# One relational graph layer: dropping the raw rows of x, and 116 row buffers instead of 20

## The chip, the core and the metric

The kernel runs on one NeuronCore of one Trainium2 chip. The metric is the device time of one execution in microseconds (us). The engines are named as in the profile: PE (TensorE; PEld is its weight load), DVE (VectorE), ACT (ScalarE), POOL (GpSimd) and SP (SyncE, which here only issues DMAs).

## What is computed

```python
h = jnp.maximum(_layernorm(x, axis=-1), 0.0)          # x: 12500 x 256, float32
hx = jnp.einsum('ni,rio->rno', h, weight)             # 8 relations, 256 -> 256
msg = hx[edge_type, src]                              # 212500 edges
agg = jax.ops.segment_sum(msg, dst, num_segments=12500)   # dst is sorted
out = x + agg * 0.5**0.5 + h_bias + (h @ loop_weight) * 0.5**0.5
```

## The kernel before

The product with the weights is moved behind the sum over edges: for each node and each relation the rows h[src] of its edges are summed first, and the sums are multiplied by the 8 weights afterwards.

**Setup.** x is read in 12 groups of 128 x 8 rows and one last group of 106 x 2 rows. For each group DVE takes the row statistics (`statistics`, `scales`), ACT normalises into PSUM and casts to float16, DVE forms the rounding remainder (`split`), and ACT's queue stores both float16 halves into a table in HBM, `h_table`, 1 KB a row (`store_group`). ACT's program issues the store of group i-1 behind the cast of group i, and that cast first waits until the store of group i-2 has landed. Three buffers hold groups of x; SP refills one when ACT has normalised it. All of it shares DMA with the lists of edges (`src`, `dst`, types), which SP loads too. Between its groups DVE also prepares the edges' slots and tests whether the graph fits the fast path (`unfit`); for these inputs it does, and the `Else` branches never run.

**Raw rows.** While the table is being made, POOL gathers the rows of x itself for 96 of the 1661 chunks of 128 edges (the last one of each of the first 96 steps, `is_raw`) straight into `raw`, 96 KB a partition, and these chunks are normalised later: statistics on DVE (`raw_statistics`), scaling on ACT (`scale_raw`), eight at a time.

**Main part.** 98 steps of 17 chunks, one step for each tile of 128 nodes. For each of the other 1565 chunks POOL issues one indirect DMA that gathers 128 table rows (`gather`, L390) into one of NB = 20 row buffers, each with its own semaphore. Every fourth gather first waits until PE has summed the chunks whose buffers it overwrites. DVE makes a one-hot matrix of the chunk (L715), PE multiplies it with the gathered rows in four float16 matmuls (L948), and DVE adds the result to a ring of five node tiles at a run-time offset (L789). A raw chunk has its own float32 one-hot and two float32 matmuls (L939) in that place. Between the chunks PE does the products of an older tile with the 8 weights and the loop weight (L897, L902) by a fixed plan (`products_at`), which packs them closer in the last steps (`END_TILES`); DVE adds x and the bias, and ACT's queue stores the tile. The last tile's products (L890) come after all chunks.

The order on each engine is its program's order. POOL does nothing but gathers after its first 2 us: raw ones first, then the gates `s_tab` (table landed), `s_flag` and `s_slot`, then the table's. The lists of destinations and types lie in the memory of the row buffers until the slots are made, which is why `s_slot` stands there.

Of the kernel before, what the change touches and what calls it, by code (L numbers as in the profile page):

```python
# [4 lines left out]
def relational_graph_layer(nc, x, src, dst, etype, weight, h_bias, loop_weight, out, edge_chunks):  # L5
# [24 lines left out]
    NB = 20  # L30
# [14 lines left out]
    RAW_GROUPS = 12  # L45
    RAW = RAW_GROUPS * G
# [24 lines left out]
    with ctx:  # L71
# [10 lines left out]
        raw = sb("raw", [P, RAW, D], fp32)  # L82
# [21 lines left out]
        raw_onehot = sb("raw_onehot", [P, P], fp32)  # L104
# [24 lines left out]

        slot = base_i[:, :].bitcast(fp32)  # L130
        key = rel.bitcast(fp32)
        tile_sums = raw[:, 0:G, :]
        ident32 = raw[:, G, 0:P]
        before = raw[:, G, P:2 * P]
        spill = raw[:, G + 1, 0:1]
        duplicate = raw[:, G + 1, 1:2]
        single = raw[:, G + 1, 2:3]
        moved = raw[:, G + 1, 3:4]
        diagonal = raw[:, G + 2, 0:P]
        masked = raw[:, G + 2, P:2 * P]  # L140
        same = raw[:, G + 3, 0:P // 2].bitcast(fp16)
        chunk_sum = raw[:, G + 4, :]
        target = raw[:, G + 5, 0:1].bitcast(i32)
# [11 lines left out]
        def sum_of(c):  # L155
            return sums[c % NSUM][:, 0:HR * W]
# [13 lines left out]
        s_raw = [sem(f"raw_rows_landed{g}") for g in range(RAW_GROUPS)]  # L170
        raw_onehot_ready = sem("raw_onehot_ready")
# [30 lines left out]
        landed = [sem(f"rows_landed{b}") for b in range(NB)]  # L202
# [44 lines left out]
        def is_raw(c):  # L247
            return c % K == K - 1 and c // K < RAW

        gathered = [c for c in range(E_CHUNKS) if not is_raw(c)]  # L250
        gather_of = {c: q for q, c in enumerate(gathered)}

        def table_chunks_before(c):
            return c - min(c // K, RAW)

# [5 lines left out]

        def raw_step(s):
            if s == 0:
                return 0
            g = (s + 4) // G
            return g if (s + 4) % G == 0 and 0 < g < RAW_GROUPS else None

# [96 lines left out]
        def _(pool):  # L364
# [10 lines left out]
            for r in range(RAW):  # L375
                c = K * r + K - 1
                if c >= FIRST_SOURCES and c - K < FIRST_SOURCES:
                    pool.wait_ge(s_src[1], 16)
                nc.gpsimd.indirect_dma_start(  # L379
                    out=raw[:, r, :], out_offset=None, in_=x[:, :],  # L380
                    in_offset=bass.IndirectOffsetOnAxis(ap=src_i[:, c:c + 1], axis=0),
                ).then_inc(s_raw[r // G], 16)
# [3 lines left out]
            def gather(q):  # L386
                if q >= NB and (q - NB) % NB_STEP == 0:
                    pool.wait_ge(summed, gathered[q - NB + NB_STEP - 1] + 1)
                c = gathered[q]
                nc.gpsimd.indirect_dma_start(  # L390
                    out=rows[:, q % NB, :], out_offset=None, in_=table[:, :],
                    in_offset=bass.IndirectOffsetOnAxis(ap=src_i[:, c:c + 1], axis=0),
                ).then_inc(landed[q % NB], 16)

            pool.wait_ge(s_flag, 1)
            unfit = pool.value_load(unfit_i[0:1, 0:1], min_val=0, max_val=1)
            with pool.If(unfit < 1):
                pool.wait_ge(s_slot, 1)
                for q in range(len(gathered)):
                    gather(q)  # L400
            with pool.Else():
                pool.wait_ge(g_prep, 1)
                for g in range(RAW_GROUPS):
                    pool.wait_ge(s_raw[g], 16 * G)
# [25 lines left out]
        def _(act):  # L430
# [36 lines left out]
            def scale_raw(g):  # L467
                i = LN_GROUPS + 1 + g
                deviation(i)
                act.wait_ge(s_scale, i + 1)  # L470
                act.wait_ge(s_raw[g], 16 * G)
                for j in range(G):
                    last = nc.scalar.activation(raw[:, G * g + j, :], raw[:, G * g + j, :], ACT.Relu,  # L473
                                                bias=shift[:, i % 2, j:j + 1], scale=rstd[:, i % 2, j:j + 1])
                last.then_inc(s_norm, 1)

# [49 lines left out]
            with act.If(unfit < 1):  # L526
                for b in range(2):
                    act.wait_ge(s_tab[b], TAB_DONE[b])
                act.wait_ge(s_split, LN_GROUPS + 1)
                for a, b in ((0, 2 * P), (2 * P, SPAN)):  # L530
                    nc.scalar.copy(ring[:, :, a:b], zeros[:, 0:1].unsqueeze(1).broadcast_to([P, HR, b - a])
                                   ).then_inc(s_zeros, 1)
                for t in range(2):
                    own_tile(t)
                own_x_tile(0)
                scale_raw(0)
                for t in range(TILES - 2):
                    if t >= 1:
                        store_tile(t - 1)
                        if t <= TILES - RING + 1:  # L540
                            clear_tile(t - 1)
                    copy_hT(t)
                    own_tile(t + 2)
                    own_x_tile(t + 1)
                    if raw_step(t + 2) is not None:
                        scale_raw(raw_step(t + 2))
                store_tile(TILES - 3)
                own_x_tile(TILES - 1)
                for i in range(2):
                    copy_hT(TILES - 2 + i, last_hT[i])  # L550
                for i in range(2):
                    store_tile(TILES - 2 + i)
# [14 lines left out]
        def _(dve):  # L567
# [142 lines left out]
            def make_onehot(c):  # L710
                if is_raw(c):
                    nc.vector.tensor_scalar(raw_onehot[:, :], lane[:, :], slot[:, c:c + 1], None, ALU.is_equal
                                            ).then_inc(raw_onehot_ready, 1)
                else:
                    nc.vector.tensor_scalar(onehot[:, c % K, :], lane[:, :], slot[:, c:c + 1], None, ALU.is_equal  # L715
                                            ).then_inc(onehot_ready, 1)

            def raw_statistics(g, k):
                i = LN_GROUPS + 1 + g
                if 1 <= k <= G:  # L720
                    if k == 1:
                        dve.wait_ge(s_raw[g], 16 * G)
                        dve.wait_ge(s_var, i)
                    last = row_statistics(k - 1, raw[:, G * g + k - 1, :])
                    if k == G:
                        link(last)
                        variances(i)
                if k == G + 1:
                    scales(i)
# [41 lines left out]
            def vector_step(s):  # L771
                count = chunks_before(s + 1) - K * s
                for k in range(count):
# [27 lines left out]
                    if raw_step(s) is not None:  # L801
                        raw_statistics(raw_step(s), k)
# [62 lines left out]
        def _(pe):  # L865
# [51 lines left out]
            def gates_of_next(c, i):  # L917
                after = c + 1
                if i == 1:
                    for a, b in ONEHOT_GROUPS:  # L920
                        if after % K == a and after < E_CHUNKS:
                            pe.wait_ge(onehot_ready, table_chunks_before(min(after - a + b, E_CHUNKS)))
                if i == 2 and turned_at.get(c, 0) > 0:
                    pe.wait_ge(hT_copied, turned_at[c])
                if i == 3 and NSUM <= after < E_CHUNKS:
                    pe.wait_ge(added, after - NSUM + 1)

            def tensor_step(s):
                count = chunks_before(s + 1) - K * s
                for k in range(count):  # L930
                    c = K * s + k
                    if is_raw(c):
                        if s % G == 0:
                            pe.wait_ge(s_norm, LN_GROUPS + 2 + s // G)
                        pe.wait_ge(raw_onehot_ready, s + 1)
                        gates_of_next(c, 1)
                        for h in range(H):
                            gates_of_next(c, 2 + h)
                            last = nc.tensor.matmul(sum_of(c)[:, h * P:(h + 1) * P], raw[:, s, h * P:(h + 1) * P],  # L939
                                                    raw_onehot[:, :], start=True, stop=True)  # L940
                    else:
                        q = gather_of[c]
                        pe.wait_ge(landed[q % NB], 16 * (q // NB + 1))
                        now = rows[:, q % NB, :]
                        for i in range(2 * H):
                            h, part = i // 2, i % 2
                            gates_of_next(c, i)
                            last = nc.tensor.matmul(sum_of(c)[:, h * P:(h + 1) * P],  # L948
                                                    now[:, part * D + h * P:part * D + (h + 1) * P],
                                                    onehot[:, k, :], start=(part == 0), stop=(part == 1))  # L950
# [43 lines left out]
            with pe.If(unfit < 1):  # L994
                pe.wait_ge(s_split, LN_GROUPS + 1)
                pe.wait_ge(onehot_ready, table_chunks_before(ONEHOT_GROUPS[0][1]))
# [47 lines left out]
```

## Time and profile before

| | |
|---|---|
| time, median of 3 runs | 2106.61 us (2105.85 to 2107.34) |
| the profiled execution's own time | 2104.47 us |
| span of that execution (first to last instruction) | 2102.7 us |
| busy: PE / DVE / ACT / POOL | 1565.4 / 1333.3 / 342.5 / 1577.2 us |
| gathers of table rows / of raw rows | 1565 / 96 |

Busy time is the time in which an engine has an instruction running. A gather on POOL is busy while its instruction is worked on; its rows land later. Idle time is put down to what ended it; "issue" means that nothing the profile shows was waited for. Times in a timeline count from the span's start.

### The profile page before, as it was taken

The page shows a single profiled execution, that of the slowest core. Times are in us where ns is not written, and L with a number is a line of the kernel's source. Part 1 is how long each engine was busy: PE and PEld are TensorE (multiplying, and loading weights), DVE is VectorE, ACT ScalarE, POOL GpSimd, SP SyncE. Part 2 cuts the span into 40 slices and gives each one's busy share as a digit, 9 for nine tenths or more (in the row PEclk, how much of TensorE's full clock was granted, in tenths as well). Part 3 has the DMA queues.
Part 4 walks back from the last instruction along what each step waited for, and adds up shares of the span by engine and source line. Part 5 has one row for each costly group of instructions (what it writes and reads, how often), then busy time and mean ns, then how long its engine had stood idle before and what let it go on. Part 6 is the DMA issues. An engine that isn't in the chain of part 4 may idle for free.

```text
span 2102.7 us, 30373 instructions
## 1 busy us (share of the span) xinstructions
PE 1565.4 (74%) x10566; PEld 1196.6 (57%) x10566; DVE 1333.3 (63%) x4138; ACT 342.5 (16%) x427; POOL 1577.2 (75%) x1669
## 2 busy tenths in 40 slices
PE   0027777787787887877878878778778787787788
PEld 0015565565665665665656656656666566565666
DVE  7755666665766656656666666665665765765654
ACT  5730201201201111111110210210201201201010
POOL 7777777777777777777777777777777777777775
PEclk9999898888888888888888888898888888988989
DMA  9963444444444444444444444444444444444443
GB/s 353 335 215 117 128 121 128 128 121 128 127 122 129 121 128 128 121 128 127 122 128 121 128 128 121 129 124 125 128 120 129 128 121 128 126 123 128 121 131 99
DMA packets 129098, 289.71 MB, mean 138 GB/s; under 512 B 31934, under 2 KB 71866, under 8 KB 125870
## 3 DMA queue, kind: packets, MB, share of 16 engines
q0 software_dynamic: 79728, 217.82, 35.3%
q10 hardware_dynamic: 44034, 51.22, 7.3%
q1 hardware_dynamic: 5180, 18.71, 2.6%
q8 instruction: 84, 1.38, 0.3%
q14 instruction: 72, 0.59, 0.1%
HBM read 262.02 MB, written 25.60 MB: 137 GB/s over the span
## 4 chain that ended last, share of the span: by engine, by line
POOL 41%; PE 24%; DMA 17%; issue 14%; DVE 1%; ACT 1%; DVEq 0%; SPq 0%; POOLq 0%; ACTq 0%
POOL rows L390 41%; PE psum L897 17%; DMA rows<-h_table,src_i 13%; PE psum L948 7%; DMA h_table<-room 4%; DMA room<-x 1%; ACT psum L456 1%; DVE stats L578 0%; DVE room L789 0%; PE psum L902 0%; POOL raw L379 0%; PE psum L890 0%; PE psum L939 0%; ACT raw L473 0%; DVE mv L585 0%
## 5 line engine op out<-in xcount | busy, mean ns | idle before, releaser
L390 POOL DMA_INDIRECT rows<-h_table,src_i x1565 | 1482.6, 947 | 477.5 <-issue 434.9
L789 DVE TENSOR_TENSOR room<-room,psum 128x256 f32 x1661 | 697.1, 420 | 650.8 <-PE psum L948 560.5
L897 PE MATMUL psum<-w_sb,room 128*128 128x256 f32 x3104 | 1042.3, 456 | 3.7 <-DVE room L789 2.0
L948 PE MATMUL psum<-onehot,rows 128*128 128x128 f16 x6260 | 678.9, 239 | 414.0 <-DMA rows<-h_table,src_i 410.1
L948 PEld LDWEIGHTS psum<-onehot,rows 128*128 128x128 f16 x6260 | 478.9, 106 | 720.7 <-DMA rows<-h_table,src_i 540.7
L897 PEld LDWEIGHTS psum<-w_sb,room 128*128 128x128 f32 x3104 | 618.3, 227 | 58.9 <-DVE result L740 2.2
L715 DVE TENSOR_SCALAR onehot<-lane,base_i 128x128 f16<-128x128 f16 x1565 | 430.3, 276 | 67.1 <-issue 1.9
L479 ACT COPY room<-zeros 128x2048 f32<-128x2048 f32 x94 | 178.4, 1898 | 1519.3 <-DVE result L743 1500.9
L902 PE MATMUL psum<-w_sb,own_hT 128*128 128x256 f32 x384 | 119.2, 393 | 0.0
L379 POOL DMA_INDIRECT raw<-x,src_i x96 | 93.6, 975 | 31.3 <-issue 28.9
L989 PE MATMUL psum<-unfit_p,ones 128*1 128x6 f32 x2 | 0.2, 168 | 113.6 <-DVE room L620 113.6
L989 PEld LDWEIGHTS psum<-unfit_p,ones 128*1 128x1 f32 x2 | 0.1, 80 | 113.6 <-issue 113.6
L939 PEld LDWEIGHTS psum<-raw_onehot,raw 128*128 128x128 f32 x384 | 58.6, 194 | 6.0 <-ACT raw L473 1.2
L939 PE MATMUL psum<-raw_onehot,raw 128*128 128x128 f32 x384 | 59.5, 278 | 0.9 <-ACT raw L473 0.9
L902 PEld LDWEIGHTS psum<-w_sb,own_hT 128*128 128x128 f32 x384 | 58.5, 191 | 0.3
L473 ACT ACTIVATE raw<-raw,shift,rstd 128x256 f32<-128x256 f32 x96 | 48.5, 587 | 16.3 <-DVE shift L613 15.0
L456 ACT ACTIVATE psum<-room,shift,rstd 128x256 f32<-128x256 f32 (+1 forms) x98 | 49.0, 553 | 4.7 <-DVE shift L613 4.7
L870 PE MATMUL psum<-ident,own 128*128 128x128 f16 x392 | 44.7, 246 | 0.0
L743 DVE TENSOR_TENSOR result<-result,bias_b 128x256 f32<-128x256 f32 x97 | 41.9, 432 | 3.3
L503 ACT COPY own_hT<-psum 128x256 f32<-128x256 f32 x96 | 35.1, 366 | 44.0 <-PE psum L870 44.0
L740 DVE SCALAR_TENSOR_TENSOR result<-psum,own_x 128x256 f32<-128x256 f32 x97 | 40.5, 418 | 0.0
L578 DVE BATCH_NORM_STATS2 stats<-room 128x6 f32<-128x256 f32 (+1 forms) x98 | 33.2, 411 | 11.5 <-DMA room<-x 11.4
(62 smaller groups left out, 257.7 us busy)
## 6 DMA issues: line engine op xcount, KB each, us to landing
rows<-h_table,src_i POOLq DMA_INDIRECT x1565, 2.8
own<-h_table ACTq DMA_DIRECT2D x97, 128.0 KB, 3.1
own_x<-x ACTq DMA_DIRECT2D x97, 128.0 KB, 3.1
out<-result ACTq DMA_DIRECT2D x97, 128.0 KB, 2.0
room<-x SPq DMA_DIRECT2D x12, 1024.0 KB, 8.1
h_table<-room ACTq DMA_DIRECT2D x12, 1024.0 KB, 7.4
w_sb<-weight SPq DMA_DIRECT2D x2, 1024.0 KB, 8.4
raw<-x,src_i POOLq DMA_INDIRECT x96, 5.5
```

Of the source, the lines that this page charges most:

```text
L379: nc.gpsimd.indirect_dma_start(out=raw[:, r, :], out_offset=None, in_=x[:, :], in_offset=bass.IndirectOffsetOnAxis(ap=src_i[:, c:c + 1], a ...
L390: nc.gpsimd.indirect_dma_start(out=rows[:, q % NB, :], out_offset=None, in_=table[:, :], in_offset=bass.IndirectOffsetOnAxis(ap=src_i[:, c ...
L456: last = nc.scalar.activation(hp[0:n, b, j, :], xg[0:n, i % XB, j, :], ACT.Relu, bias=shift[0:n, b, j:j + 1], scale=rstd[0:n, b, j:j + 1])
L473: last = nc.scalar.activation(raw[:, G * g + j, :], raw[:, G * g + j, :], ACT.Relu, bias=shift[:, i % 2, j:j + 1], scale=rstd[:, i % 2, j: ...
L479: nc.scalar.copy(ring[:, :, ring_slot(t):ring_slot(t) + P], zeros[:, :].unsqueeze(1).broadcast_to([P, HR, P])).then_inc(cleared, 1)
L715: nc.vector.tensor_scalar(onehot[:, c % K, :], lane[:, :], slot[:, c:c + 1], None, ALU.is_equal).then_inc(onehot_ready, 1)
L789: nc.vector.tensor_tensor(window, window, sum_of(c).rearrange("p (a w) -> p a w", w=W), ALU.add).then_inc(added, 1)
L870: last = nc.tensor.matmul(ps_hT[:, h * P:(h + 1) * P], own[:, b, part * D + h * P:part * D + (h + 1) * P], ident[:, :], start=(part == 0), ...
L897: nc.tensor.matmul(ps_out[:, 0:D], nodes[:, m, :], w_sb[:, h, r, :], start=(m == 0), stop=False)
L902: last = nc.tensor.matmul(ps_out[:, 0:D], own_nodes[:, h, :], w_sb[:, h, R, :], start=False, stop=(h == H - 1))
L939: last = nc.tensor.matmul(sum_of(c)[:, h * P:(h + 1) * P], raw[:, s, h * P:(h + 1) * P], raw_onehot[:, :], start=True, stop=True)
L948: last = nc.tensor.matmul(sum_of(c)[:, h * P:(h + 1) * P], now[:, part * D + h * P:part * D + (h + 1) * P], onehot[:, k, :], start=(part = ...
```

## The change

The 96 raw rows go: POOL no longer gathers from x during setup, and DVE, ACT and PE lose the steps that normalise and sum those chunks. All 1661 chunks are gathered from the table, after it is stored, and summed in the same way. The memory of `raw` goes to the row buffers, of which there are now 116. Two neighbouring buffers share one semaphore, so there are 58, and PE waits once for each pair of chunks, until both have landed. The scratch tiles of the path that isn't taken here move from `raw` into the row buffers.

```diff
-    NB = 20
+    NB = 116
+    PER_SEM = 2
...
-        raw = sb("raw", [P, RAW, D], fp32)
-        raw_onehot = sb("raw_onehot", [P, P], fp32)
...
-        s_raw = [sem(f"raw_rows_landed{g}") for g in range(RAW_GROUPS)]
-        landed = [sem(f"rows_landed{b}") for b in range(NB)]
+        landed = [sem(f"rows_landed{b}") for b in range(NB // PER_SEM)]
...
+        def landed_with(c):
+            return landed[c % NB // PER_SEM]
+
+        def landed_by(c):
+            return 16 * (PER_SEM * (c // NB) + min(PER_SEM, E_CHUNKS - c // PER_SEM * PER_SEM))
...
             pool.wait_ge(s_src[0], 16)
-            for r in range(RAW):
-                c = K * r + K - 1
-                if c >= FIRST_SOURCES and c - K < FIRST_SOURCES:
-                    pool.wait_ge(s_src[1], 16)
-                nc.gpsimd.indirect_dma_start(
-                    out=raw[:, r, :], out_offset=None, in_=x[:, :],
-                    in_offset=bass.IndirectOffsetOnAxis(ap=src_i[:, c:c + 1], axis=0),
-                ).then_inc(s_raw[r // G], 16)
+            pool.wait_ge(s_src[1], 16)
             for b in range(2):
                 pool.wait_ge(s_tab[b], TAB_DONE[b])
-            def gather(q):
-                if q >= NB and (q - NB) % NB_STEP == 0:
-                    pool.wait_ge(summed, gathered[q - NB + NB_STEP - 1] + 1)
-                c = gathered[q]
+            def gather(c):
+                if c >= NB and (c - NB) % NB_STEP == 0:
+                    pool.wait_ge(summed, c - NB + NB_STEP)
                 nc.gpsimd.indirect_dma_start(
-                    out=rows[:, q % NB, :], out_offset=None, in_=table[:, :],
+                    out=rows[:, c % NB, :], out_offset=None, in_=table[:, :],
                     in_offset=bass.IndirectOffsetOnAxis(ap=src_i[:, c:c + 1], axis=0),
-                ).then_inc(landed[q % NB], 16)
+                ).then_inc(landed_with(c), 16)
...
-                for q in range(len(gathered)):
-                    gather(q)
+                for c in range(E_CHUNKS):
+                    gather(c)
...
-            def scale_raw(g):
-                i = LN_GROUPS + 1 + g
-                deviation(i)
...
-            def raw_statistics(g, k):
...
-                    if is_raw(c):
-                        if s % G == 0:
-                            pe.wait_ge(s_norm, LN_GROUPS + 2 + s // G)
-                        pe.wait_ge(raw_onehot_ready, s + 1)
...
-                        q = gather_of[c]
-                        pe.wait_ge(landed[q % NB], 16 * (q // NB + 1))
-                        now = rows[:, q % NB, :]
+                    if c % PER_SEM == 0:
+                        pe.wait_ge(landed_with(c), landed_by(c))
+                    now = rows[:, c % NB, :]
```

## Rows read from the trace of the kernel before

**Rows 1.** The page: busy time of PE, and the chain that ended last.

```profile
PE 1565.4 (74%) x10566; PEld 1196.6 (57%) x10566; DVE 1333.3 (63%) x4138; ACT 342.5 (16%) x427; POOL 1577.2 (75%) x1669
...
POOL 41%; PE 24%; DMA 17%; issue 14%; DVE 1%; ACT 1%; DVEq 0%; SPq 0%; POOLq 0%; ACTq 0%
```

**Rows 2.** The table's gathers: durations; idle before them (us, times); landing.

```profile
L390 POOL DMA_INDIRECT rows<-h_table,src_i x1565: 940/946/1195, 127.6 to 2085.7; - x196
...
  issue: 434.9, 1425
  PE psum L948: 42.6, 140
...
DMA to landing us min/median/max: 2.6/2.8/6.0
```

**Rows 3.** Timeline of POOL at the seam of setup and main part (start, duration, idle).

```profile
3.97 1.10 POOL L379 DMA_INDIRECT raw<-x,src_i  x1 [2.33 <-DMA src_i<-src]
...
125.58 0.95 POOL L379 DMA_INDIRECT raw<-x,src_i  x1 [0.30 <-issue]
127.63 0.94 POOL L390 DMA_INDIRECT rows<-h_table,src_i  x1 [1.11 <-issue]
128.87 0.95 POOL L390 DMA_INDIRECT rows<-h_table,src_i  x1 [0.30 <-issue]
```

**Rows 4.** Timeline of POOL: its last gather.

```profile
2085.71 0.95 POOL L390 DMA_INDIRECT rows<-h_table,src_i  x1 [0.30 <-issue]
```

**Rows 5.** The raw gathers of setup: durations in ns, first and last start.

```profile
L379 POOL DMA_INDIRECT raw<-x,src_i x96: 942/946/2666, 4.0 to 125.6; - x96
```

**Rows 6.** Busy time in one step of the main part (17 chunks).

```profile
560.00:580.00 20.00, 15.95 (x107) 12.32 (x106) 11.99 (x36) 2.17 (x2) 15.13 (x17) 0.84 0.45 131
```

**Rows 7.** The costliest groups: PE's matmuls of table chunks and of raw chunks.

```profile
L948 PE MATMUL psum<-onehot,rows 128*128 128x128 f16 x6260 | 678.9, 239 | 414.0 <-DMA rows<-h_table,src_i 410.1
...
L939 PE MATMUL psum<-raw_onehot,raw 128*128 128x128 f32 x384 | 59.5, 278 | 0.9 <-ACT raw L473 0.9
```

**Rows 8.** DVE's busy time in two stretches of setup.

```profile
6.66:33.27 26.61, 24.14 (x96) 1.00 0.95 366
33.27:115.15 81.88, 65.99 (x218) 1.00 0.93 338
```

**Rows 9.** Waits of the first 130 us (total, times, longest).

```profile
ACT room L462 <- DMA h_table<-room: 17.2, 9, 4.1
...
DVE room L620 <- ACT room L462: 10.0, 7, 2.6
```

**Rows 10.** The table's stores: durations and starts; from issue to landing.

```profile
L442 ACTq DMA_DIRECT2D h_table<-room x13: 338/338/504, 24.7 to 115.0; - x13
...
DMA to landing us min/median/max: 4.3/7.4/10.0
```

**Rows 11.** POOL's DMA queue in the first 130 us (packets, MB, share).

```profile
q0 software_dynamic: 4608, 12.59, 27.5%
```

**Rows 12.** Timeline of DVE: the last splits of setup, and the release by the table.

```profile
105.18 2.29 DVE L620 TENSOR_TENSOR room<-psum,room 128x2048 f16<-128x2048 f32 x1 [2.21 <-ACT room L462]
...
111.17 2.29 DVE L620 TENSOR_TENSOR room<-psum,room 128x2048 f16<-128x2048 f32 x1 [2.63 <-ACT room L462]
114.23 0.69 DVE L620 TENSOR_TENSOR room<-psum,room 106x512 f16<-106x512 f32 x1 [0.77 <-ACT room L462]
...
126.13 0.27 DVE L839 MEMSET room<- 128x256 f32 x1 [6.18 <-DMA h_table<-room]
```

**Rows 13.** DMA queues from 113.5 to 126.1 us, the last stores' landing.

```profile
q0 software_dynamic: 518, 1.41, 35.1%
q10 hardware_dynamic: 252, 1.27, 28.4%
```

**Rows 14.** Busy time of the engines in the last 54 us of sums.

```profile
2036.40:2090.40 54.00, 48.25 (x340) 39.81 (x340) 27.17 (x78) 5.56 (x7) 38.07 (x41) 0.94 0.43 128
```

**Rows 15.** Timeline of PE: the sum of the last chunk.

```profile
2089.97 0.39 PE L948 MATMUL psum<-onehot,rows 128*128 128x128 f16 x4
```

More of the change, by code:

```diff
@@ L43, in relational_graph_layer @@
     XB = 3
-    RAW_GROUPS = 12
-    RAW = RAW_GROUPS * G
     FIRST_SOURCES = 512
@@ L128, in relational_graph_layer @@
         rel = rows_room[:, 2 * C:3 * C].bitcast(i32)
+        GENERAL = -(-3 * C * 4 // (4 * D)) + 1
+        spare = rows[:, GENERAL:GENERAL + G + 6, :].rearrange("p k d -> p (k d)").bitcast(fp32).rearrange(
+            "p (k d) -> p k d", d=D)
         slot = base_i[:, :].bitcast(fp32)
         key = rel.bitcast(fp32)
[L132 to L143, printed above, removed]
+        tile_sums = spare[:, 0:G, :]
+        ident32 = spare[:, G, 0:P]
+        before = spare[:, G, P:2 * P]
+        spill = spare[:, G + 1, 0:1]
+        duplicate = spare[:, G + 1, 1:2]
+        single = spare[:, G + 1, 2:3]
+        moved = spare[:, G + 1, 3:4]
+        diagonal = spare[:, G + 2, 0:P]
+        masked = spare[:, G + 2, P:2 * P]
+        same = spare[:, G + 3, 0:P // 2].bitcast(fp16)
+        chunk_sum = spare[:, G + 4, :]
+        target = spare[:, G + 5, 0:1].bitcast(i32)
         zeros_row = room[:, 0:HR * P]
@@ L169, in relational_graph_layer @@
         s_steps = sem("edges_steps_loaded")
-        s_raw = [sem(f"raw_rows_landed{g}") for g in range(RAW_GROUPS)]
-        raw_onehot_ready = sem("raw_onehot_ready")
         s_key_room = sem("general_room_free")
@@ L245, in general_turn @@
                 engine.wait_ge(g_added, 16 * c)
[L247 to L254, printed above, removed]
+        def landed_with(c):
+            return landed[c % NB // PER_SEM]
+        def landed_by(c):
+            return 16 * (PER_SEM * (c // NB) + min(PER_SEM, E_CHUNKS - c // PER_SEM * PER_SEM))
         def ring_slot(t):
@@ L260, in chunks_before @@
             return min(K * s, E_CHUNKS)
[L262 to L266, printed above, removed]
         def chunks_of(t):
@@ L398, in _ @@
                 pool.wait_ge(s_slot, 1)
-                for q in range(len(gathered)):
-                    gather(q)
+                for c in range(E_CHUNKS):
+                    gather(c)
             with pool.Else():
                 pool.wait_ge(g_prep, 1)
-                for g in range(RAW_GROUPS):
-                    pool.wait_ge(s_raw[g], 16 * G)
                 nc.gpsimd.memset(ident32, 0.0).then_inc(s_const, 1)
@@ L465, in _ @@
             store_group(LN_GROUPS)
-            def scale_raw(g):
-                i = LN_GROUPS + 1 + g
-                deviation(i)
[L470 to L475, printed above, removed]
             def clear_tile(t):
@@ L535, in _ @@
                 own_x_tile(0)
-                scale_raw(0)
                 for t in range(TILES - 2):
@@ L544, in _ @@
                     own_x_tile(t + 1)
-                    if raw_step(t + 2) is not None:
-                        scale_raw(raw_step(t + 2))
                 store_tile(TILES - 3)
@@ L710, in make_onehot @@
             def make_onehot(c):
-                if is_raw(c):
[L712 to L716, printed above, removed]
-            def raw_statistics(g, k):
[L719 to L729, printed above, removed]
+                nc.vector.tensor_scalar(onehot[:, c % K, :], lane[:, :], slot[:, c:c + 1], None, ALU.is_equal
+                                        ).then_inc(onehot_ready, 1)
             def merge_spill(t):
@@ L800, in vector_step @@
                         scale_product(scaled_at[c], P, scaled_at[c] % 2, ps_out)
-                    if raw_step(s) is not None:
-                        raw_statistics(raw_step(s), k)
                 if s % RING == 0:
@@ L921, in gates_of_next @@
                         if after % K == a and after < E_CHUNKS:
-                            pe.wait_ge(onehot_ready, table_chunks_before(min(after - a + b, E_CHUNKS)))
+                            pe.wait_ge(onehot_ready, min(after - a + b, E_CHUNKS))
                 if i == 2 and turned_at.get(c, 0) > 0:
@@ L931, in tensor_step @@
                     c = K * s + k
-                    if is_raw(c):
-                        if s % G == 0:
-                            pe.wait_ge(s_norm, LN_GROUPS + 2 + s // G)
-                        pe.wait_ge(raw_onehot_ready, s + 1)
[L936 to L941, printed above, removed]
-                        q = gather_of[c]
-                        pe.wait_ge(landed[q % NB], 16 * (q // NB + 1))
-                        now = rows[:, q % NB, :]
[L945 to L950, printed above, removed]
+                    if c % PER_SEM == 0:
+                        pe.wait_ge(landed_with(c), landed_by(c))
+                    now = rows[:, c % NB, :]
+                    for i in range(2 * H):
+                        h, part = i // 2, i % 2
+                        gates_of_next(c, i)
+                        last = nc.tensor.matmul(sum_of(c)[:, h * P:(h + 1) * P],
+                                                now[:, part * D + h * P:part * D + (h + 1) * P],
+                                                onehot[:, k, :], start=(part == 0), stop=(part == 1))
                     last.then_inc(summed, 1)
@@ L995, in _ @@
                 pe.wait_ge(s_split, LN_GROUPS + 1)
-                pe.wait_ge(onehot_ready, table_chunks_before(ONEHOT_GROUPS[0][1]))
+                pe.wait_ge(onehot_ready, ONEHOT_GROUPS[0][1])
                 for s in range(STEPS):
```

## The prediction

> **What bounds the kernel now.** I read the page first. PE is busy for 74% of the span and POOL for 75%, and the chain names POOL first and PE second [rows 1], so the page alone doesn't decide. The next view is therefore the gather line by itself. A gather takes 0.946 us with hardly any spread, and POOL idles 434.9 + 42.6 = 477.5 us before 1565 of them, 0.305 us each [rows 2]. The idle time that is put down to PE, the gate on free buffers, is 42.6 / 140 = 0.304 us a time, and that put down to "issue" is 434.9 / 1425 = 0.305. So the gate never held POOL: the 0.30 us is part of every gather, waited for or not. The timeline says the same: the raw gathers, which have no gate between them at all, show the same 0.95 + 0.30 [rows 3]. POOL is thus full from its first gather of a table row at 127.63 us [rows 3] to its last one at 2085.71 [rows 4], one every (2085.71 - 127.63) / 1564 = 1.252 us. PE has slack beside it: 15.95 us of work in a step of 16 gathers and 20.0 us [rows 6], and its waits are for landed rows [rows 7]. The kernel is setup until 127.6, then a count of gathers times 1.252, then a tail of 2102.7 - 2085.71 = 17.0 us from the last gather to the end.
>
> **The change, part by part.** *The 96 gathers.* Before, they start at 4.0 and the last one at 125.58 us [rows 3, 5], while the table is made and POOL has nothing else that it could do; they cost the end next to nothing. Now the same 96 chunks are gathered from the table, in the stretch that POOL bounds. The main part goes from 1564 to 1660 spacings: 96 x 1.252 = +120.2 us. Bounds for one of them: 0.946 + 0.30 = 1.246 us, the bare sum [rows 2], and (125.58 - 3.97) / 95 = 1.280, the mean of the raw ones with their few long ones [rows 3, 5]; that is 119.6 to 122.9 us for all. I take the table's own spacing, since it is the same instruction on the same rows.
>
> *116 buffers instead of 20, two to a semaphore.* The gate lets POOL run 112 chunks ahead of PE instead of 16. But POOL does not stand at that gate now, and rows land 2.8 us after their issue [rows 2], so two or three are on their way at a time. I cost it at 0: it would gain only if POOL waited. PE's wait for a pair holds the even chunk back by one spacing, 1.25 us. Queued behind it on PE are that chunk's matmuls and the products planned next; DVE's add waits for these, and POOL's gate only 112 chunks later. What hides it is PE's slack of some 4 us a step [rows 6]. The cover is thinnest at the end, where PE is busy for 48.25 of 54.0 us [rows 14]; there it may cost up to one spacing.
>
> *What DVE, ACT and PE lose.* Statistics, scaling, the float32 one-hots and matmuls of raw chunks. A raw chunk cost PE 4 x 0.278 us, a table chunk 4 x 0.239 [rows 7], so PE's step is, if anything, shorter, while 17 gathers make it last 17 x 1.252 = 21.3 us. None of the three sets the end of a step, so this is 0 too.
>
> *Setup without raw traffic.* This is the one term that gives something back. Raw rows are 12.59 MB, and their queue took 27.5% of the DMA engines' time in the first 130 us [rows 11]. The table's stores, which follow one another because each cast waits for the store before last, land in 7.4 us in the middle and 4.3 at best [rows 10]; ACT waited 17.2 us for them, and DVE 10.0 us for ACT [rows 9]. With that share gone the stores should land within DVE's own work for a group, and DVE becomes the bound of setup. DVE idles (26.61 - 24.14) + (81.88 - 65.99) = 18.4 us between 6.66 and 115.15 [rows 8]. Of this, the gaps before the last three splits, 2.21 + 2.63 + 0.77 = 5.6 us, are ACT's own latency at the end of the pipeline [rows 12], and I keep them; the other 12.8 I take away. The last split then ends at 114.92 - 12.8 = 102.2 instead of 114.92.
>
> From there to the table's landing it took 126.13 - 114.92 = 11.2 us [rows 12]. In that stretch POOL's queue had 35.1 of 63.5 parts of the busy time [rows 13]: if the stores only shared, 11.2 x 28.4 / 63.5 = 5.0 us are left; if they didn't, 11.2. Neither row decides, and I take the middle, 8. The table lands at 110.2, and with POOL's 1.1 us between the gates and the first gather [rows 3] POOL starts at 111.3 instead of 127.63: -16.3 us. Bounds: all of DVE's idle time gone and the best landing, 114.92 - 18.4 + 4.3 + 1.1 = 102.0; nothing gained, 126.13 + 1.1 = 127.2.
>
> The last of these stores has 106 partitions. The Trainium skill, page "DMA: Bandwidth & Descriptors", section on why a DMA increments its semaphore by 16, says that such a DMA uses only as many engines as divide its slowest dimension, the largest number up to 16, which is 2 here. With the page's 27 GiB/s for each engine its 217 KB would take an estimated 3.7 us, and the sum would be 4.3 us lower; no view that I have separates the engines, so the middle above stands.
>
> *The tail.* 17.0 us before. PE summed the last chunk 4.3 us after its gather began [rows 4, 15] though rows land in 2.8 [rows 2], so PE was up to 1.5 us late. It enters the end less loaded now, but waits for pairs; I take half, 16.3 us (bounds 15.5 to 17.0).
>
> **The sum.** 111.3 + 1660 x 1.252 (2078.3) + 16.3 = 2205.9 us of span. The profiled execution's own time is 2104.47 for a span of 2102.7, +1.8, and the median of the runs, 2106.61, is 2.1 above it: 2205.9 + 1.8 + 2.1 = 2209.8 us, 4.9% slower. By the bounds: 102.0 + 2077.7 + 15.5 + 3.9 = 2199.1 to 127.2 + 2081.0 + 17.0 + 3.9 = 2229.1.
>
> **The rivals.** *Setup gets no shorter.* The table is paced by something that raw rows don't share (ACT's order of cast and store, the slow last store), and lands at 126.1 as before. For it speaks the 11.2 us landing of the last stores, with over a third of the DMA time idle by then [rows 12, 13]; against it, the 17.2 us that ACT waits for stores [rows 9]. 2209.8 + 15.9 = 2225.7 us.
>
> *More gathers in flight win: not slower.* If a gather's 0.30 us, or part of the 0.95, were a wait for earlier gathers' rows or for the semaphore, 116 buffers could let POOL issue faster. It decides at a spacing of (2102.7 - 111.3 - 16.3) / 1660 = 1.190 us: below that the kernel isn't slower. At the extreme PE bounds the steps, 98 x 15.95 + 111.3 + 16.3 + 3.9 = 1695 us. Against it: the first two of the table, at 127.63 and 128.87 with nothing in flight, and the raw ones, eight to a semaphore and with no buffer to wait for, go at the same 1.25 [rows 3]. The Trainium skill, page "DMA: Bandwidth & Descriptors", section "Anatomy of one DMA", speaks for this side: about 2 us of a gather would be fixed, mostly the wait for the write's receipt, and many descriptors can be made before their cost shows. By that rule depth would count and issue would not; this trace shows 1.25 us of POOL for each 128 rows.
>
> *PE becomes the bound at the end.* In the last 44 chunks, 22 pairs could each hold PE for 1.25 us, 27.5 us; 54.0 - 48.25 = 5.8 of them are idle time now [rows 14], and 21.8 are left: up to 2231.6 us. Against it: while PE is behind, both rows of a pair have long landed and the wait is free.
>
> **How the numbers follow.** Forecast 0.77, setup no shorter 0.13, PE at the end 0.05, something else that is slower 0.02, more in flight 0.03. A difference under 0.2% (4 us) is no change that a measurement of this kernel can tell. The predicted time is the forecast's, 2209.8. The range holds it and the first rival, 2198 to 2228. All cases but one are slower: slower 0.96, same 0.01, faster 0.03.
>
> **What would show it.** 1661 gathers with 0.946 us and 0.30 us between, hence a spacing of 1.252; the first one at 102 to 118 us and the table's last landing about 1.1 us before it; hardly any wait of ACT for stores; DVE busy nearly without a gap until about 102; idle POOL before the table; PE's waits for rows in every second chunk only, and longer in sum. A spacing under 1.19, or a POOL that shows waits for PE with a length of its own, would make the forecast wrong.

## The result, and the profile after

The changed kernel takes 2217.43 us (median of 8 runs, 2216.16 to 2218.70) against 2106.87 us before (8 runs): a ratio of 1.0526, 95% interval 1.0515 to 1.0538. It is 5.3% slower; 2209.8 us had been forecast, with a range of 2198 to 2228.

The page after, busy time and the chain that ended last; they answer to [rows 1]:

```profile
PE 1546.1 (70%) x10566; PEld 1184.5 (53%) x10566; DVE 1283.3 (58%) x3874; ACT 291.7 (13%) x319; POOL 1573.3 (71%) x1669
...
POOL 47%; PE 19%; issue 16%; DMA 14%; DVE 3%; ACT 1%; DVEq 0%; POOLq 0%; SPq 0%; ACTq 0%
```

No engine is busy for longer than before, and the kernel takes longer. POOL's share of busy time falls, because it now idles through setup, while its share of the chain rises from 41% to 47%.

The gathers after, by their line (L372 now): durations in ns, idle time before them (us, times), time to landing; they answer to [rows 2]:

```profile
L372 POOL DMA_INDIRECT rows<-h_table,src_i x1661: 942/946/1154, 119.9 to 2197.0; - x185
its engine sat idle before it (us, times) until:
  issue: 576.1, 1504
  PE psum L886: 47.8, 157
...
DMA to landing us min/median/max: 2.6/2.8/4.8
```

And POOL's timeline, first and last gathers; it answers to [rows 3, 4]:

```profile
119.92 1.10 POOL L372 DMA_INDIRECT rows<-h_table,src_i  x1 [118.28 <-issue]
121.33 0.95 POOL L372 DMA_INDIRECT rows<-h_table,src_i  x1 [0.30 <-issue]
...
2197.00 0.95 POOL L372 DMA_INDIRECT rows<-h_table,src_i  x1 [0.30 <-issue]
```

With 116 buffers a gather still takes 0.946 us and still has 0.30 us before it (47.8 / 157 = 0.304 where the gate on buffers is named), and rows still land in 2.8 us. One wait of 118.28 us for the table is new: that is where the raw gathers were. The span comes apart as the forecast had it:

| us | before | forecast | after |
|---|---|---|---|
| first gather of a table row | 127.63 | 111.3 | 119.92 |
| from the first to the last gather | 1958.1 (1564 x 1.2520) | 2078.3 (1660 x 1.252) | 2077.1 (1660 x 1.2513) |
| from the last gather to the end | 17.0 | 16.3 | 19.9 |
| span | 2102.7 | 2205.9 | 2216.9 |

The large term is right to 1.2 us. Setup was to give back 16.3 us and gave 7.7, and the end grew by 2.9 us where 0.7 less was forecast.

Setup after: the waits of its first 112 us (total, times, longest), which answer to [rows 9]:

```profile
DVE stats L545 <- DMA room<-x: 12.6, 6, 5.4
...
DVE room L587 <- ACT room L442: 4.2, 3, 2.8
...
ACT room L442 <- DMA h_table<-room: 1.7, 3, 1.1
```

ACT's wait for stores falls from 17.2 to 1.7 us, as foreseen, but DVE's wait for x doesn't fall. Before, it was:

```profile
DVE stats L578 <- DMA room<-x: 11.4, 7, 5.7
```

Of the 12.6 us now, 5.4 are the first load, and 7.2 come later. The timeline of DVE, ACT and SP shows the ring behind them:

```profile
64.50 24.07 SPq L295 DMA_DIRECT2D room<-x  x4
...
68.64 4.00 ACT L436 ACTIVATE psum<-room,shift,rstd 128x256 f32<-128x256 f32 x8 [0.70 <-DVE shift L580]
79.87 2.71 DVE L545 BATCH_NORM_STATS2 stats<-room 128x6 f32<-128x256 f32 x8 [0.77 <-DMA room<-x]
84.09 0.17 DVE L580 SCALAR_TENSOR_TENSOR shift<-mv,rstd 128x8 f32<-128x8 f32 x1
84.29 4.00 ACT L436 ACTIVATE psum<-room,shift,rstd 128x256 f32<-128x256 f32 x8 [0.70 <-DVE shift L580]
```

ACT has normalised a group at 72.64; only then does SP load the group three further on into its buffer. It lands at 79.87, 7.2 us later, and its statistics start at once. Statistics and scales end at 84.26, ACT starts on the group before that one and is done at 88.29, where the next load for this ring can start: 15.65 us for two groups, since DVE takes the statistics one group ahead. The last load, of 106 partitions, could start only at 88.29 as well, and its statistics began 10 us later; it alone is 3.5 of the 7.2 us:

```profile
98.26 0.75 DVE L545 BATCH_NORM_STATS2 stats<-room 106x6 f32<-106x256 f32 x2 [3.48 <-DMA room<-x]
```

The end of setup on DVE, which answers to [rows 12], and three stretches by engines (the last three columns are granted clock, DMA share, GB/s):

```profile
108.92 0.69 DVE L587 TENSOR_TENSOR room<-psum,room 106x512 f16<-106x512 f32 x1 [0.36 <-ACT room L442]
...
118.14 0.27 DVE L787 MEMSET room<- 128x256 f32 x1 [3.63 <-DMA h_table<-room]
```

```profile
6.66:109.61 102.95, 0.19 (x2) 0.11 (x2) 88.81 (x313) 76.94 (x125) 0.00 (x0) 1.00 0.68 254
112.00:117.50 5.50, 0.00 (x0) 0.00 (x0) 2.51 (x16) 0.00 (x0) 0.00 (x0) 1.00 0.13 39
2147.84:2153.60 5.76, 5.76 (x22) 4.59 (x23) 1.67 (x5) 2.27 (x2) 4.24 (x6) 0.56 0.49 149
```

DVE still idles 102.95 - 88.81 = 14.1 us of setup, not 5.6. The table lands 8.5 us after the last split. For most of that time, at 112 to 117.5 us, the DMA engines are busy for a share of 0.13, about two of the 16, and move 39 GB/s; this is the last store, 212 KB from 106 partitions. The Trainium skill's page "DMA: Bandwidth & Descriptors", section on why a DMA increments its semaphore by 16, has a DMA use the largest number of engines up to 16 that divides its slowest dimension, which is 2 for 106 partitions. This trace agrees. The estimate of 3.7 us, from the page's 27 GiB/s for each engine, was too short for the transfer: at 39 GB/s it took some 5.5 us, and the store in front and the way to the semaphore come on top of that.

The closing stretch on PE, from the first product of the tightly planned tiles to the last chunk's sum ([rows 15]):

```profile
2146.03 1.00 PE L886 MATMUL psum<-onehot,rows 128*128 128x128 f16 x8 [1.42 <-DMA rows<-h_table,src_i]
2147.84 2.93 PE L845 MATMUL psum<-w_sb,room 128*128 128x256 f32 x6 [0.81 <-DVE result L690]
...
2204.40 0.39 PE L886 MATMUL psum<-onehot,rows 128*128 128x128 f16 x4
```

The eight matmuls at 2146.03 are a pair of chunks, 1616 and 1617, which waited for 1617's rows. The six that follow take 2.93 us; the same six took 1.56 before. The granted clock differs: 0.56 in those 5.8 us, most of the time the lower of the two levels (1.2 GHz), against 1.00, the upper one (2.4 GHz), before:

```profile
2036.40 1.56 PE L897 MATMUL psum<-w_sb,room 128*128 128x256 f32 x6 [0.17 <-DVE result L740]
...
2036.40:2040.00 3.60, 3.60 (x25) 3.11 (x26) 1.67 (x5) 2.17 (x2) 2.69 (x4) 1.00 0.53 159
```

### The profile page after: what moved, and what is told of

It reads as the page before. It is cut to its first block, busy times and chain, and to the rows that moved or that the text cites. A ratio compares the mean times of both kernels' runs of the same rounds, so it can differ in the third digit from the quotient of the medians.

```text
span 2216.9 us, 29846 instructions
## 1 busy us (share of the span) xinstructions
PE 1546.1 (70%) x10566; PEld 1184.5 (53%) x10566; DVE 1283.3 (58%) x3874; ACT 291.7 (13%) x319; POOL 1573.3 (71%) x1669
## 4 chain that ended last, share of the span: by engine, by line
POOL 47%; PE 19%; issue 16%; DMA 14%; DVE 3%; ACT 1%; DVEq 0%; POOLq 0%; SPq 0%; ACTq 0%
POOL rows L372 47%; PE psum L845 13%; DMA rows<-h_table,src_i 12%; PE psum L886 6%; DMA room<-x 1%; DVE stats L545 1%; ACT psum L436 1%; DMA h_table<-room 1%; DVE room L587 0%; PE psum L838 0%; DVE room L739 0%; DVE mv L552 0%; PE psum L850 0%; PE psum L818 0%; DVE unfit_p L616 0%
## 5 line engine op out<-in xcount | busy, mean ns | idle before, releaser
L372 POOL DMA_INDIRECT rows<-h_table,src_i x1661 | 1572.3, 947 | 624.0 <-issue 576.1
L886 PE MATMUL psum<-onehot,rows 128*128 128x128 f16 x6644 | 702.8, 242 | 552.8 <-DMA rows<-h_table,src_i 548.1
L886 PEld LDWEIGHTS psum<-onehot,rows 128*128 128x128 f16 x6644 | 521.5, 109 | 858.4 <-DMA rows<-h_table,src_i 678.5
L678 DVE TENSOR_SCALAR onehot<-lane,base_i 128x128 f16<-128x128 f16 x1661 | 452.8, 273 | 69.7 <-issue 1.8
L850 PE MATMUL psum<-w_sb,own_hT 128*128 128x256 f32 x384 | 126.6, 413 | 0.0
L818 PE MATMUL psum<-ident,own 128*128 128x128 f16 x392 | 50.4, 268 | 0.0
L545 DVE BATCH_NORM_STATS2 stats<-room 128x6 f32<-128x256 f32 (+1 forms) x98 | 33.2, 410 | 12.8 <-DMA room<-x 12.6
L818 PEld LDWEIGHTS psum<-ident,own 128*128 128x128 f16 x392 | 36.0, 124 | 0.0
L587 DVE TENSOR_TENSOR room<-psum,room 128x2048 f16<-128x2048 f32 (+1 forms) x13 | 28.1, 2162 | 4.2 <-ACT room L442 4.2
L442 ACT CAST room<-psum 128x2048 f16<-128x2048 f32 (+1 forms) x13 | 23.0, 1767 | 2.0 <-DMA h_table<-room 1.7
L501 ACT COPY room<-zeros 128x4096 f32<-128x4096 f32 (+1 forms) x2 | 8.8, 4454 | 9.2 <-DMA h_table<-room 9.2
```

The lines of the kernel that those rows point to most:

```text
L372: nc.gpsimd.indirect_dma_start(out=rows[:, c % NB, :], out_offset=None, in_=table[:, :], in_offset=bass.IndirectOffsetOnAxis(ap=src_i[:, c ...
L545: return nc.vector.bn_stats(stats[0:n, j, :], rows_in)
L818: last = nc.tensor.matmul(ps_hT[:, h * P:(h + 1) * P], own[:, b, part * D + h * P:part * D + (h + 1) * P], ident[:, :], start=(part == 0), ...
L850: last = nc.tensor.matmul(ps_out[:, 0:D], own_nodes[:, h, :], w_sb[:, h, R, :], start=False, stop=(h == H - 1))
L886: last = nc.tensor.matmul(sum_of(c)[:, h * P:(h + 1) * P], now[:, part * D + h * P:part * D + (h + 1) * P], onehot[:, k, :], start=(part = ...
```

## The experiments

Medians of the same kernel differ by some 0.2% from chip to chip. What is compared below ran on one chip, or is compared by its ratio to the kernel before on the same chip.

**The changed kernel again**, as the base of the runs beside it.

> The changed kernel once more, as the base for the runs beside it. Both theories: 2217 us (2215 to 2220), first gather of a table row at 119 to 121 us, one every 1.251 us, 19 to 20 us from the last gather to the end.

2219.66 us, first gather at 119.8, spacing 1.2515 us, 20.2 us at the end.

**Twenty buffers again.** The disputed part undone, the raw rows still gone:

```diff
-    NB = 116
-    PER_SEM = 2
+    NB = 20
+    PER_SEM = 1
...
```

> Raw rows stay gone, but 20 row buffers with a semaphore each, as before the change. Theory A (POOL is full with 1.25 us a gather, deeper buffers are worth nothing, and the pairs cost some 3 us at the end, where PE has no slack): spacing 1.251 us as with 116, the last gather at 2197, the end 16.5 to 17.5 us behind it, so 2214 us (2212 to 2216). Theory B (the 116 buffers hide part of the gathers' latency): POOL waits for PE with a length of its own, spacing above 1.26, 2232 us or more. Theory C (pairs cost nothing, the longer end is chance): 2217 us.

The scratch tiles of the path that isn't taken get memory of their own here, which the twenty buffers leave free. 2218.30 us (2216.28 to 2218.88), ratio to the kernel before 1.0512 (1.0497 to 1.0526), beside 1.0520 (1.0504 to 1.0537) of the changed kernel. The gathers, as above:

```profile
L370 POOL DMA_INDIRECT rows<-h_table,src_i x1661: 942/947/1142, 121.5 to 2201.2; - x185
its engine sat idle before it (us, times) until:
  issue: 588.3, 1538
  PE psum L884: 37.5, 123
```

Theory B falls: with a sixth of the buffers POOL waits no longer than with 116 (37.5 / 123 = 0.305 us). The whole slowdown is there without any of the 116 buffers. The end is 15.0 us instead of 20.2, as theory A had it and more, but the median is only 1.4 us lower, since this run started 1.7 us later and its spacing was 1.2528. So theory A has its mechanism, but not its total: 2218.30 lies outside its 2212 to 2216 and nearer to theory C's 2217.

**Four to a semaphore**, the sharing doubled:

```diff
-    PER_SEM = 2
+    PER_SEM = 4
```

> The changed kernel with four row buffers to a semaphore instead of two: the suspected cost of the shared semaphore doubled. Theory A (the first chunk whose products close the kernel waits for its whole group, and PE can't catch up from there): that chunk, number 1617, now waits for chunk 1619, 2.5 us more, so 22 to 23 us from the last gather to the end and 2220 us (2218 to 2223); start and spacing unchanged. Theory C (sharing is free while PE has slack): 2217 us.

2222.80 us (2219.90 to 2224.85), ratio 1.0538 (1.0523 to 1.0552). The first product of the closing stretch comes 6.9 us after chunk 1617's gather began (2144.76), 2.5 more than with pairs (4.4), as theory A said:

```profile
2150.05 0.62 PE L886 MATMUL psum<-onehot,rows 128*128 128x128 f16 x8 [2.33 <-DMA rows<-h_table,src_i]
2151.67 1.56 PE L845 MATMUL psum<-w_sb,room 128*128 128x256 f32 x6 [1.01 <-DVE result L690]
```

But the end was 19.3 us, not 22 to 23: in this execution the six matmuls had full clock and took 1.56 us, not 2.93. So the wait is the sharing's, and here a longer wait came without the low clock.

**Raw traffic alone.** 80 gathers of raw rows, never used:

```diff
+            for r in range(80):
+                nc.gpsimd.indirect_dma_start(
+                    out=rows[:, 20 + r, :].bitcast(fp32), out_offset=None, in_=x[:, :],
+                    in_offset=bass.IndirectOffsetOnAxis(ap=src_i[:, K * r + K - 1:K * r + K], axis=0),
+                ).then_inc(s_extra[r // G], 16)
...
+            for i in range(10):
+                pool.wait_ge(s_extra[i], 16 * G)
```

> The changed kernel with 80 gathers of raw rows of x put back on POOL during setup, into row buffers, and never summed; the output is that of the changed kernel. POOL is done with them at about 106 us, before the table lands. Theory A (raw traffic slows the loads of x and the stores of the table, and that is the whole of what setup gained): DVE's release by the table at 124 to 126 instead of 118 us, and 2224 us (2222 to 2226). Theory B (setup got shorter for another reason): release at 118, 2217 us.

2226.64 us, 7.0 more than the changed kernel beside it and 0.6 above theory A's range. POOL's last raw gather starts at 112.5, and DVE is released by the table at 124.94 instead of 118.06:

```profile
124.94 0.27 DVE L795 MEMSET room<- 128x256 f32 x1 [3.41 <-DMA h_table<-room]
```

With 80 of the 96 gathers back, 6.9 of the 8.0 us are gone by which the change had brought the release forward (126.13 to 118.14). What setup gained is the raw traffic.

**Half of the raw rows**, in the kernel before:

```diff
-    RAW_GROUPS = 12
+    RAW_GROUPS = 6
```

> The kernel before with 48 raw chunks instead of 96, its 20 buffers and single semaphores untouched; 1613 gathers go to the table. Theory A (the price is 1.252 us for each gather moved behind the table, less what setup gives back): setup still has half of the raw traffic, so the first table gather comes at 120 to 124 us, the last one 1612 x 1.252 = 2018 us later, and the end 17 us behind it: 2160 us, 2163 if the chip is as slow as in the runs before. Theory B (the price comes with the 116 buffers or the pairs): 2107 to 2112 us.

2163.43 us, ratio 1.0253 (1.0236 to 1.0270), about half-way to the changed kernel's. With 20 buffers and single semaphores, 48 gathers behind the table cost about half of what 96 do:

```profile
L390 POOL DMA_INDIRECT rows<-h_table,src_i x1613: 941/949/1197, 121.9 to 2143.5; - x180
```

Theory A holds; the price goes with the count of gathers that POOL can no longer do in setup.

**Four buffers for x**, which opens the ring:

```diff
-    XB = 3
+    XB = 4
...
-        xg = room[:, 0:XG].rearrange("p (b g d) -> p b g d", b=XB, g=G)
+        xg = rows[:, 24:24 + XB * G, :].rearrange("p k d -> p (k d)").bitcast(fp32).rearrange(
+            "p (b g d) -> p b g d", b=XB, g=G)
...
```

> The changed kernel with four buffers for groups of x instead of three; they lie in row buffers that are free during setup. Theory A (setup is now paced by a ring: a load of x starts when ACT has normalised the group three before it, lands 7.2 us later, and DVE, scales and ACT add some 8.8 us, 16 us for two groups): the ring opens, DVE no longer waits for x (7 us now), release by the table at 110 to 113 instead of 118, and 2213 us beside the 2219.7 of the repeated run. Theory B (the order of ACT's casts and stores paces it): 118 and 2219 us.

2215.92 us, ratio 1.0499 (1.0481 to 1.0516). DVE's waits for x are down to the first load, and its release is at 112.2:

```profile
DVE stats L546 <- DMA rows<-x: 5.4, 1, 5.4
```

```profile
112.23 0.27 DVE L788 MEMSET room<- 128x256 f32 x1 [3.61 <-DMA h_table<-room]
```

The ring, with the last load that stood behind it, held the release for 5.9 us. The changed kernel didn't run on this chip; by the ratios this one is 0.2% lower, with overlapping intervals, so in the total the gain isn't shown by this run. The spacing was 1.2540 us here, against 1.2515 in the repeated run, which takes 4 us of it back.

**Six buffers for x.** `XB = 6` in the same place.

> The same with six buffers for groups of x. Theory A: nothing more than four give, within 2 us, since DVE's own work and the stores bound setup then. Theory B: 118 us and 2219 us as before.

2218.18 us; release at 114.75, 2.5 us later than with four. The loads of x stand in front of the edges' list now, for which DVE waits 2.5 us that it didn't wait before. More than four give nothing, and cost a little more than the 2 us that theory A allowed.

**Half the rows in a gather**, to see what its 0.95 us is made of:

```diff
-                    out=rows[:, c % NB, :], out_offset=None, in_=table[:, :],
-                    in_offset=bass.IndirectOffsetOnAxis(ap=src_i[:, c:c + 1], axis=0),
+                    out=rows[0:64, c % NB, :], out_offset=None, in_=table[:, :],
+                    in_offset=bass.IndirectOffsetOnAxis(ap=src_i[0:64, c:c + 1], axis=0),
...
```

> The changed kernel, but each gather fetches 64 rows instead of 128 and PE sums these alone; it leaves out the second half of every chunk's edges. Theory A (POOL makes the descriptors row by row, and its 0.95 us scale with the rows while the 0.30 us between stays): spacing 0.75 to 0.85 us; then PE, with 15.8 us a step, takes over at 0.93 us a chunk: 1690 to 1750 us. Theory B (a fixed cost for each instruction): spacing 1.25 us and 2217 us.

2157.54 us. Theory A, mine, falls:

```profile
L372 POOL DMA_INDIRECT rows<-h_table,src_i x1661: 900/906/1145, 119.3 to 2130.5; - x185
```

64 rows less take 0.040 us off an instruction of 0.946, and the spacing goes from 1.251 to 1.212 us, so theory B is the nearer one. Almost all of a gather on POOL is a price for the instruction.

**Single semaphores, 58 of them**, so that only the pairing is undone, **both repairs**, and **pairs in the kernel before**, with the changed kernel once more beside them:

```diff
-    NB = 116
-    PER_SEM = 2
+    NB = 58
+    PER_SEM = 1
```

```diff
...
-                        pe.wait_ge(landed[q % NB], 16 * (q // NB + 1))
+                        if q % 2 == 0:
+                            pe.wait_ge(landed[q % NB // 2], 16 * (2 * (q // NB) + min(2, len(gathered) - q)))
```

> The changed kernel a third time, the base for the three runs beside it: 2217 to 2220 us, 18 to 20 us from the last gather to the end.

> The changed kernel with 58 row buffers and a semaphore for each: as many semaphores as with 116 in pairs, so only the pairing is undone. Theory A (the pair holds back the first product of the closing stretch by one gather, and PE can't make that up): that product 3.2 to 3.4 us after chunk 1617's gather began instead of 4.4 to 4.6, the end 15 to 17 us behind the last gather, 3 us less than the changed kernel beside it (2 to 5 less). Theory C (what the pairs cost is within the spread of the runs): the same median within 1 us.

> Both repairs at once, four buffers for x and single semaphores with 58 row buffers: if each does what it did alone, release by the table at 112 us, the end 15 to 17 us behind the last gather, and 6 to 9 us less than the changed kernel beside it, so some 2210 us: still 100 us slower than the kernel before, since all 1661 gathers stand behind the table.

> The kernel before, raw rows and 20 buffers kept, with its row buffers paired two to a semaphore, the one part alone. Chunk 1617 is there the first of its pair and waits for the next gather. Theory A: its product 4.4 to 4.7 us after the gather began instead of 3.4, and 1 to 4 us more than the kernel before in the same call. Theory C: no difference, within 0.05%.

| | median us (range) | ratio to before | product after 1617's gather | last gather to end |
|---|---|---|---|---|
| changed, again | 2217.60 (2215.83 to 2218.97) | 1.0523 | 4.45 | 19.3 |
| 58 single | 2214.49 (2213.49 to 2219.72) | 1.0509 | 3.13 | 17.6 |
| 58 single, four x buffers | 2209.64 (2207.61 to 2215.41) | 1.0485 | 3.24 | 17.2 |
| before, paired | 2106.20 (2103.99 to 2109.24) | 0.9997 (0.9988 to 1.0006) | 4.30 | 20.3 |

PE at the start of the closing stretch, with single semaphores:

```profile
2148.95 0.40 PE L886 MATMUL psum<-onehot,rows 128*128 128x128 f16 x4 [0.94 <-DMA rows<-h_table,src_i]
2149.25 2.05 PE L845 MATMUL psum<-w_sb,room 128*128 128x256 f32 x6
```

In each pairing the product comes 0.9 to 1.3 us later than without, about the spacing of the next gather. In the profiles of whole gathers the end is longer with pairs: 17.9 to 20.3 us in seven, against 15.0 to 17.6 in five with single semaphores. In the total this is hardly there: 3.1 us between the first two rows, whose ranges overlap by one execution, and nothing in the kernel before (theory C), although its end grew from 17.0 to 20.3 us; the first gather was 0.7 us earlier there and the spacing 1.2509 instead of 1.2520. So what the pairs cost in the total stays between 0 and some 3 us.

The lines above show a slow start without pairs too (2.05 us for six matmuls). In the first 5.8 us of the closing stretch the granted clock was 0.52 to 0.72 in all seven profiles with pairs and in two of the five with single semaphores, and 1.00 in the other three and with four to a semaphore. Pairs are thus not needed for the low clock; whether they make it likelier stays open.

Four buffers for x are 4.9 us lower than three there, both with 58 single semaphores. Both repairs take 8.0 us off the changed kernel and leave it 101.6 us behind the kernel before. None of these kernels beats that one: POOL is full in it from 4 us on.

## Why the prediction was right, and where it was off

- **POOL bounds the main part and the 0.30 us is part of a gather: right.** Spacing 1.2513 with 116 buffers and 1.2528 with 20; the waits for PE have no length of their own in either.
- **96 more spacings, +120.2 us: right.** 2077.1 - 1958.1 = +119.0. Half of the raw rows gave about half of the price.
- **116 buffers at 0: right**, by the run with 20.
- **Setup, -16.3 us: mis-sized.** It gave 7.7. The step that failed is "DVE becomes the bound of setup" with all but 5.6 us of its idle time gone. Stores did land early enough, but a ring of three buffers for x, 15.65 us for two groups, took over as the pace, and the last load of x behind it came late; four buffers removed DVE's waits for x. So the last split ended at 109.6 and not at 102.2, which is most of the miss. The 5.6 us that were kept as ACT's own latency were misread in part: before the change ACT waited 1.6 and 1.5 us for stores ahead of two of these three splits, and 3.2 us are left now. The landing after the last split was 8.5 us where the middle, 8, had been taken. POOL then needed 119.92 - 118.14 = 1.8 us to its first gather, not 1.1. The 1.1 had been counted from the end of a raw gather, which came 0.4 us behind the release at 126.13; where the rest comes from isn't shown.
- **The end, 16.3 us: mis-sized.** It was 19.9. The pair before the first closely planned product costs 1.2 us, which is within the one spacing allowed for it, but the bound of 17.0 us for the whole end didn't add it. The rest goes with the granted clock there, 0.56 for 5.8 us where it was 1.00 before. From its first closely planned product to the last chunk PE took 53.4 to 54.2 us in the four profiles of whole gathers whose first 5.8 us ran at 1.00, the kernel before among them, and 55.2 to 56.9 in the nine with 0.52 to 0.72 there. The prediction took PE's durations from a stretch that began at the upper level.
- **PE, DVE and ACT at 0: right.** Each is busy for less time and none of it shows. The sums 4 x 0.278 and 4 x 0.239 count time twice, since a chunk's matmuls overlap: by busy time [rows 7] a raw chunk took PE 59.5 / 96 = 0.62 us and a table chunk 678.9 / 1565 = 0.43. The reading, that a raw chunk is the dearer one, holds.
- **The rivals.** The likeliest, that setup gets no shorter, lies 8 us above the result, as the forecast lies 8 us below it: setup gave about half of what was forecast. PE at the end, for which up to 21.8 us had been allowed, shows as 2.9 us. More gathers in flight gained nothing, so issue and not depth is the limit here. The Trainium skill's rule in "DMA: Bandwidth & Descriptors", "Anatomy of one DMA", that making descriptors costs little, agrees in one point with the half gathers (rows add 0.0006 us each) and not in what it was weighed for: the instruction itself costs POOL 1.25 us.
- **Luck in the total.** The span came out 11.0 us above the forecast (2216.9 against 2205.9), the median only 7.6. The 3.9 us that were added to get from span to median turned out as 0.5, because this time the profiled execution (2218.92 us) lay 1.5 us above the median and not 2.1 below it.

Left open: the spacing of the same gathers was 1.2509 to 1.2541 us over the runs with whole gathers, up to 5 us in the whole, without a clear pattern by buffers, pairs or x; and which activity of PE goes before the low clock at the start of the closing stretch.

## What to carry to other kernels

An engine that only issues is a budget: count its instructions, and which of them can be issued before the data that the others need is there. Moving work from a stretch in which that engine is free into the one that it bounds costs its full price, here 1.25 us a gather, however much work the others save. More buffers buy nothing until the issuer shows a wait with a length of its own; and where a resource's relief should speed a stage up, look for the ring (load, use, free the buffer) that paces it next.

## What the runs showed of the hardware

An indirect gather costs POOL 0.946 us with 128 rows and 0.906 with 64, plus 0.30 us before the next: an estimated 1.17 us that don't depend on rows, by a line through the two. A store of 106 partitions ran on about two of 16 DMA engines (share 0.13, 39 GB/s) while the kernel waited for it. The same six float32 matmuls took 1.56 us at a granted clock of 1.00 and 2.93 us in a stretch at 0.56.
